# Moving the first expert block into the attention sweep, spacing scatters, and moving small work between engines in an attention and mixture-of-experts kernel

## What was changed

- Block 0's normalisation, transposes, the copy of the transposed rows and its gating are placed among the last steps of the sweep; the expert stage's wait for the down weights moves from its start to step 3.
- GpSimd executes pairs of tiny multiplies ("rest") between some scatters; the last four scatters of the sweep's rows, which stood after blocks 2, 5, 8 and 11, stand after blocks 2, 5, 18 and 22; the last batch group's ranking stands one step later.
- The router's part leaves its PSUM bank by ScalarE instead of VectorE, and VectorE's reading of that bank waits for it. Token numbers are written by GpSimd instead of VectorE. One of the two 32-row copies in the expert stage moves from VectorE to ScalarE.
- The eight padding stores stand in steps 6 to 11 instead of every sixth step from 10 to 52. The down weights' last two parts are placed in steps 16 and 20 of the sweep instead of 58 and 62; every second part loads its 32 different rows alone and takes the other 96 from its neighbour by a ScalarE copy, and the additions on GpSimd stand a step later.

```diff
-SUMS_AT = sorted([*range(TB * 2 + 3, B, TB), B - 6, B - 2])
+SUMS_AT = sorted([*range(TB * 2 + 3, B, TB), TB * 4, TB * 5])
 assert len(SUMS_AT) == 2 * E
+ADDED_AT = [t + 1 for t in SUMS_AT]
+ROWS_AT = [2, 5, 18, 22]
+RESTS_AT = [2, 3, 4, 5, 6, 7, 18, 22, 23]
+PADDED_AT = [6, 7, 8, 8, 9, 9, 10, 11]
+assert len(PADDED_AT) == E
 TICKS = 2 * NQ + 3
 TALLY, EARLY_TABLE = TB * BA + 4, TB * BA + 14
-RANKED, SHARED, COUNTED, SUMMED, TABLE, OVERLAP, SKIP = 1, 5, 7, 21, 25, 26, 30
+RANKED, SHARED, COUNTED, SUMMED, TABLE, OVERLAP, SKIP = 2, 5, 7, 21, 25, 26, 30
 RX, RC, RE = 11, 6, 16
 assert RC % 2 == 0
...
+        def down_rows(i):
+            return slice(0, P) if i % 2 == 0 else slice(KG, P)
...
-                if n % 6 == 4 and (n - 10) // 6 in range(E):
-                    at = (PADS + [NOWHERE])[(n - 10) // 6]
-                    if n == 10:
-                        sp.wait_ge(pad_set, 2)
-                    sp.dma_start(x1_rows[at:at + P, :], pad[:, D:ZW]).then_inc(padded[0], 16)
+                for i in range(E):
+                    if n == PADDED_AT[i]:
+                        at = (PADS + [NOWHERE])[i]
+                        if i == 0:
+                            sp.wait_ge(pad_set, 2)
+                        sp.dma_start(x1_rows[at:at + P, :], pad[:, D:ZW]).then_inc(padded[0], 16)
                 if n + 6 in SUMS_AT:
                     i = SUMS_AT.index(n + 6)
-                    sp.dma_start(dn_part(i).bitcast(F32), dn[:, i % 2, i // 2, :]).then_inc(dn_loaded, 16)
+                    if i % 2 == 0:
+                        sp.dma_start(dn_part(i).bitcast(F32), dn[:, i // 2, :]).then_inc(dn_loaded, 16)
+                    else:
+                        sp.dma_start(dn_part(i)[KG:P, :].bitcast(F32), dn_rest[:, i // 2, :]).then_inc(dn_loaded, 16)
...
+                if t == B:
+                    experts = {0: expert_at(0)}
+                    turn_h(0)
...
-            pe.wait_ge(dn_ready, 2 * E)
-            experts = {0: expert_at(0)}
             for t in range(TICKS):
                 turn, into, gated, back = (in_tick(t, i) for i in range(4))
-                if t == 1:
-
-                    pe.wait_ge(part_ready, B)
                 if t == 2:
                     pe.wait_ge(x1_ready, B - 1)
                 if t == 3:
                     pe.wait_ge(x1_ready, B)
-                if turn is not None:
+                    pe.wait_ge(dn_ready, 2 * E)
+                if t == 1:
+                    gate_up(into, experts[into])
+                    pe.wait_ge(part_ready, B)
+                if turn is not None and t >= 1:
                     turn_h(turn)
-                if into is not None:
+                if into is not None and t != 1:
                     gate_up(into, experts[into])
                 if t + 1 < 2 * NQ:
                     experts[t + 1] = expert_at(t + 1)
@@ -610,7 +628,15 @@
                 act.wait_ge(dn_loaded, 16 * (i + 1))
...
+                if i == 1:
+                    act.wait_ge(dn_hi_set, 1)
+                own = down_rows(i)
+                act.activation(dn_hi[own, i % 2, :].bitcast(F32R), dn_part(i)[own, :].bitcast(F32), ACT.Copy, scale=const_sb[own, SIGN:SIGN + 1]).then_inc(dn_hi_ready, 1)
+            def down_same(i):
+                act.wait_ge(dn_ready, i)
+                act.copy(dn_part(i)[0:KG, :], dn_part(i - 1)[0:KG, :].bitcast(F32)).then_inc(dn_low_left, 1)
...
+            def keep_part(n):
+                m, b = divmod(n, TB)
+                act.wait_ge(scores_done, n + 1)
+                act.activation(x_sb[:, n % RX, D:D + E], sc_ps[:, S:S + E], ACT.Copy, scale=std1[:, m % 2, b:b + 1]).then_inc(part_ready, 1)
...
+                if t == B:
+                    normalise(0)
                 if in_sweep(t, 2):
                     keep_pT(t - 2)
+                if in_sweep(t, 1):
+                    keep_part(t - 1)
                 if in_sweep(t, 2) and t % 2 == 0:
                     keep_prod((t - 2) // 2)
                 if t + 2 in SUMS_AT:
                     down_hi(SUMS_AT.index(t + 2))
                 if t in SUMS_AT:
-                    down_left(SUMS_AT.index(t))
+                    i = SUMS_AT.index(t)
+                    if i % 2 == 0:
+                        down_left(i)
+                    else:
+                        down_same(i)
                 if in_sweep(t, 0):
                     keep_xT(t)
                 if in_sweep(t, 1):
...
+                if t == B:
+                    keep_hT(0)
...
+                act.wait_ge(hi_ready, q + 1)
+                act.copy(ggT_a[KG:P, q % 2, :], ggT_a[0:Q, q % 2, :].bitcast(F32)).then_inc(again_hi, 1)
...
+                dve.wait_ge(part_ready, n + 1)
                 if n >= 2:
                     dve.wait_ge(prob_ready, n - 1)
                 dve.tensor_tensor_reduce(masked[:, n % 2, :], sc_ps[:, 0:S], zeros[:], -SCALE, 3e38, ALU.add, ALU.min,
                                          rowmin[:, n % 2, :]).then_inc(masked_ready, 1)
...
+            gated(0)
+            which_best(B - 1)
...
-                dve.tensor_copy(ggT_a[KG:P, q % 2, :], ggT_a[0:Q, q % 2, :].bitcast(F32))
-                dve.tensor_copy(ggT_b[KG:P, q % 2, :], ggT_a[2 * Q:KG, q % 2, :].bitcast(F32)).then_inc(again, 1)
+                dve.tensor_copy(ggT_b[KG:P, q % 2, :], ggT_a[2 * Q:KG, q % 2, :].bitcast(F32)).then_inc(again_lo, 1)
...
+            def number(m):
+                own = slice(TB * m % RE, TB * m % RE + TB)
+                pool.tensor_scalar(xe[:, own, TOKEN].bitcast(I32), const_sb[:, IDS:IDS + TB], float(TB * P * m), None, ALU.add).then_inc(token_ready, 1)
...
+                pool.wait_ge(dn_hi_ready, i + 1)
                 pool.tensor_tensor(dn_part(i), dn_part(i).bitcast(F32), dn_hi[:, i % 2, :], ALU.add).then_inc(dn_ready, 1)
+            def rest(i):
+                if i >= 1:
+                    pool.wait_ge(rested, 2 * i)
+                pool.tensor_tensor(pause[:, 1, :], pause[:, 0, :], pause[:, 0, :], ALU.mult).then_inc(rested, 1)
+                pool.wait_ge(rested, 2 * i + 1)
+                pool.tensor_tensor(pause[:, 0, :], pause[:, 1, :], pause[:, 1, :], ALU.mult).then_inc(rested, 1)
...
-                if t in SUMS_AT:
-                    down_parts(SUMS_AT.index(t))
+                if t in ADDED_AT:
+                    down_parts(ADDED_AT.index(t))
...
-            for n in range(SWEEP - 10, B - TB):
-                scatter_x1(n)
+            rests = iter(range(2 * len(RESTS_AT) + TB))
+            last = range(SWEEP - 10, B - TB)
+            scatter_x1(last[0])
+            rest(next(rests))
+            scatter_x1(last[1])
             norms(NB - 1)
+            number(NB - 1)
+            scatter_x1(last[2])
             gaps(NB - 1)
+            scatter_x1(last[3])
             turn_gaps(NB - 1)
             for q in range(2 * NQ):
                 scatter_block(q)
-                if q % 3 == 2 and q // 3 in range(TB):
-                    scatter_x1(B - TB + q // 3)
+                if q in RESTS_AT:
+                    rest(next(rests))
+                if q in ROWS_AT:
+                    scatter_x1(B - TB + ROWS_AT.index(q))
+                    rest(next(rests))
...
-    back = np.stack([np.concatenate([down[:Q], lora_b, lora_b, down[Q:], again], 0) for again in (down[:Q], down[Q:])], 1)
+    back = np.concatenate([down[:Q], lora_b, lora_b, down[Q:], down[:Q]], 0)
```

More of the change, by code:

```diff
@@ L93, with xattn_moe @@
 NCONST = PACK + len(GROUPS)
-def xattn_moe(nc, x, cc, mask, wg, dn, g, consts, out):
+def xattn_moe(nc, x, cc, mask, wg, dn, dn_rest, g, consts, out):
     with ExitStack() as stack:
@@ L130, in xattn_moe @@
         base = sb("base", [2 * E], BF16)
-        nhalf = sb("nhalf", [2, TB])
+        nhalf, pause = sb("nhalf", [2, TB]), sb("pause", [2, 2])
         pad, zeros = sb("pad", [ZW]), sb("zeros", [S])
@@ L191, in xattn_moe @@
         mask_loaded = sem("mask_loaded")
-        set_up, ones_set, pad_set, before_ready = sem("set_up"), sem("ones_set"), sem("pad_set"), sem("before_ready")
+        rested, set_up, ones_set, pad_set, before_ready = sem("rested"), sem("set_up"), sem("ones_set"), sem("pad_set"), sem("before_ready")
         st1_done, mv1_ready, early_step, norm_step, xn_ready = map(sem, ("st1_done", "mv1_ready", "early_step", "norm_step", "xn_ready"))
@@ L201, in xattn_moe @@
             sem, ("strips_done", "strips_ready", "prod_done", "prod_ready", "part_ready"))
-        after_set = sem("after_set")
+        after_set, dn_hi_set = sem("after_set"), sem("dn_hi_set")
         top_ready, which_ready, pair_ready, gap_step, turn_step, lexp_ready, hot_ready = map(
@@ L213, in xattn_moe @@
         row_left = [sem(f"row_left{i}") for i in range(RI)]
-        h_ready, hT_done, hT_ready, gu_done, th_ready, t1_ready, gg_ready, ggT_done, hi_ready, lo_ready, again, y_done, z_ready = map(
+        h_ready, hT_done, hT_ready, gu_done, th_ready, t1_ready, gg_ready, ggT_done, hi_ready, lo_ready, again_hi, again_lo, y_done, z_ready = map(
```

(87 more changed lines are left out.)

## The program it belongs to

```python
x = x + _L0_xattn_ref(_layernorm(x), ctx_2048, mask)      # per batch: softmax(x ctx^T / sqrt(512)) ctx
x = x + _L0_ffn_ref(_layernorm(x), G, gate_w, up_w, down_w, lora_A, lora_B)

def _L0_ffn_ref(x, G, gate_w, up_w, down_w, lora_A, lora_B):
    scores = softmax(x @ G)                                 # 8 experts
    value, indices = top_k(scores, 2)
    w = einsum('bsk,bske->bse', value, one_hot(indices, 8))
    gated = silu(einsum('bsh,efh->bsef', x, gate_w)) * einsum('bsh,efh->bsef', x, up_w)
    out = einsum('bsef,bse,ehf->bsh', gated, w, down_w)
    lr = einsum('bsh,erh->bser', x, lora_A)
    return out + einsum('bser,bse,ehr->bsh', lr, w, lora_B)
```

## Baseline

| | before |
|---|---|
| time, median of 3 runs | 508.13 us (507.87 to 509.74) |
| the profiled execution's own time | 509.01 us |
| span of the profile | 507.1 us |
| TensorE busy | 489.7 us (97%) |
| VectorE busy | 463.5 us (91%) |
| ScalarE busy | 343.3 us (68%) |
| GpSimd busy | 293.5 us (58%) |
| DMA, mean | 189.10 MB, 373 GB/s |

### One profiled run, no edit

How to read it: one execution, slowest core, us unless ns; L and a number is a source line. 1 busy time by engine, 2 the same in 40 slices (tenths; PEclk the granted TensorE clock), 3 DMA queues, 4 the chain that set the end, 5 groups by cost and what they waited for, 6 DMA issues and landing times.

```text
span 507.1 us, 16154 instructions
## 1 busy us (share of the span) xinstructions
PE 489.7 (97%) x4040; PEld 434.8 (86%) x4040; DVE 463.5 (91%) x1843; ACT 343.3 (68%) x927; POOL 293.5 (58%) x423
## 2 busy tenths in 40 slices
PE   8999999999999999899998999999999999999993
PEld 7888888888888887689987999898999999999992
DVE  5899999999999998799988999988999999999995
ACT  4777888878777788677776887777444444444441
POOL 4227776677768768856874445444445445445454
PEclk9999999999999999999999999999999999999997
DMA  8999999999999999999999999989999999999731
GB/s 312 400 338 326 405 404 399 407 408 387 412 406 400 403 338 322 384 376 413 411 415 373 400 406 383 315 322 381 416 413 416 417 416 416 416 413 413 315 151 70
DMA packets 65607, 189.10 MB, mean 373 GB/s; under 512 B 9582, under 2 KB 9710, under 8 KB 65520
## 3 DMA queue, kind: packets, MB, share of 16 engines
q1 hardware_dynamic: 44352, 120.20, 62.3%
q0 software_dynamic: 20800, 67.65, 33.6%
q10 hardware_dynamic: 368, 0.22, 0.2%
HBM read 114.04 MB, written 78.73 MB: 380 GB/s over the span
## 4 chain that ended last, share of the span: by engine, by line
PE 53%; DVE 5%; issue 3%; POOL 2%; ACT 1%; POOLq 0%; ACTq 0%; DVEq 0%
PE rd L519 13%; PE bank L519 12%; PE bank L497 11%; PE rd L535 6%; PE rd L536 6%; PE rd L526 3%; DVE z_own L1086 1%; PE bank L370 1%; DVE xe L797 1%; DVE ggT_a L1075 1%; DVE ggT_b L1076 0%; DVE t L1059 0%; POOL z_rows L1198 0%; POOL x_rows L1186 0%; DVE z_shared L1086 0%
## 5 line engine op out<-in xcount | busy, mean ns | idle before, releaser
L674 ACT COPY hT<-bank 128x512 f32<-128x512 f32 x140 | 82.0, 586 | 51.2 <-PE bank L497 50.3
L1186 POOL DMA_INDIRECT x_rows<-xe x64 | 64.8, 1012 | 41.0 <-DVE xe L797 22.6
L519 PE MATMUL bank<-wg_sb,hT 128*128 x560 | 80.3, 286 | 0.4 <-ACT hT L674 0.4
L519 PE MATMUL rd<-wg_sb,hT 128*128 x560 | 80.2, 286 | 0.0
L370 PE MATMUL bank<-cc_sb,xnT 128*128 128x136 f32 x512 | 80.1, 286 | 0.0
L519 PEld LDWEIGHTS bank<-wg_sb,hT 128*128 128x128 f32 x560 | 72.6, 190 | 0.6 <-issue 0.6
L519 PEld LDWEIGHTS rd<-wg_sb,hT 128*128 128x128 f32 x560 | 72.6, 190 | 0.1
L535 PE MATMUL rd<-dn_a,ggT_a 128*128 x140 | 67.1, 479 | 2.2 <-DVE ggT_b L1076 1.3
L370 PEld LDWEIGHTS bank<-cc_sb,xnT 128*128 128x128 f32 x512 | 68.4, 191 | 0.3
L1201 POOL DMA_INDIRECT out_x<-z_shared x41 | 39.9, 972 | 43.2 <-DVE z_shared L1086 39.0
L1086 DVE SCALAR_TENSOR_TENSOR z_shared<-rd,z_shared 128x512 f32<-128x512 f32 x77 | 57.7, 749 | 1.9 <-PE rd L536 0.2
(11 more groups left out here) (185 smaller groups left out, 1185.5 us busy)
## 6 DMA issues: line engine op xcount, KB each, us to landing
cc_sb<-in_cc SPq DMA_DIRECT2D x64, 532.0 KB, 7.4
z_shared<-z_rows SPq DMA_DIRECT2D x41, 516.0 KB, 15.1
x_sb<-in_x SPq DMA_DIRECT2D x64, 256.0 KB, 6.4
z_own<-z_rows SPq DMA_DIRECT2D x29, 516.0 KB, 14.7
z_shared<-x_rows SPq DMA_DIRECT2D x36, 260.0 KB, 9.5
z_own<-x_rows SPq DMA_DIRECT2D x34, 260.0 KB, 7.9
z_rows<-pad SPq DMA_DIRECT2D x8, 516.0 KB
wg_sb<-in_wg SPq DMA_DIRECT2D x8, 288.0 KB, 5.7
```

The costliest lines, as they stand in the source:

```text
L519: mm = pe.matmul(gu_ps[q % 2][:, 0:GU], hT[:, q % 2, k, :], wg_flat[:, bass.ds(at + k * GU, GU)], start=(k == 0), stop=(k == KD - 1))
L674: act.copy(hT[:, q % 2, :, :], hT_ps[q % 2][:].rearrange("p (k s) -> p k s", k=KD)).then_inc(hT_ready, 1)
L1186: pool.indirect_dma_start(out=x1_rows[:, :], out_offset=rows_at(row, ROW1), in_=row, in_offset=None, bounds_check=ROWS - 1, oob_is_err=Fal ...
```

## On the chip

New time over old: 1.0282, so slower.

The changed kernel takes 522.94 us (median of 10 runs, 520.34 to 531.23) against 508.63 us before (median of 10 runs, 507.87 to 509.98): 1.0282 times the time, 95% interval 1.025 to 1.0313. Two of the ten runs, 528.34 and 531.23 us, fell in a slower state of the chip, and the ratio leaves them out. It is slower by 2.8%, where 501.0 was forecast. The profiled execution took 525.76 us, 2.8 more than the median. Its trace lags by 3.1 us from the first block on: TensorE's granted clock was 0.50 from 9.1 to 15.9 us, which no trace of a later experiment has there.

What follows compares the result with a forecast made beforehand. The prediction took VectorE to set the sweep's pace, with TensorE the next limit, and TensorE to pace the expert steps. It summed 508.1 - 5 (sweep) - 2 (stages meeting) = 501.1 and predicted 501.0 us, range 494.5 to 508.0.

Steps and rivals of the forecast that it cites:

- the rests on GpSimd and the two later scatters may delay the second table's blocks a little: Expert steps: GpSimd's tiny multiplies and two scatters moved later might slightly delay blocks of the second table; no time assigned.
- 5 us for the routing part off VectorE: Sweep: the routing part occupies VectorE 0.14 us a block, 9.0 us over 64 blocks; about half given back, 5 us less.
- 2 us where the stages meet: Sweep to expert stage: with block 0's preparation inside the sweep, the first expert matmul closely follows the last readout, 2 us less.
- The rival named for the other side: Early steps: 2.1 MB of paddings starve loads, VectorE's new wait on ScalarE eats the rest, 511 us; slower had chance 0.12.
- ScalarE's load: Sweep: ScalarE takes on a fifth of a microsecond per step on top of 24.8 of 30 us busy, a reason for giving back gain.

## Afterwards

### Why the prediction was wrong

The prediction was 501.0 us in a range of 494.5 to 508.0: 5 us less in the sweep, because the routing part leaves VectorE, and 2 us less where the stages meet. The changed kernel takes 522.9 us, 2.8% more than before. The gains that the prediction counted are partly there. What it left out are waits for GpSimd, and they are the whole loss. Lags below are how much later the same VectorE instruction of a block starts than in the kernel before.

- **Main cause.** GpSimd's list, in order, was made late in two places. With the rests (the pairs of tiny multiplies between scatters) left out and the last scatters put back in their old order the kernel takes 512.7 us, with the additions of the down weights one step earlier 515.4, with both (below, the repaired kernel) 505.8, 17.1 us under the changed kernel and 0.9936 times the kernel before. Nothing else of the change was undone there. The additions, set a step later, kept ScalarE waiting 1.7 and 1.9 us in steps 17 and 21 of the sweep, and behind ScalarE's wait stood the copy that TensorE needs. ScalarE's work had one step of room behind the addition it waits for; in the kernel before it had six, and the down parts brought into steps 16 and 20 had already taken four. The rests and the interleaved scatters made ScalarE wait 2.9 us for the router's gaps and TensorE 1.6 and 2.6 us for two more small tables of GpSimd's, the second table and the lanes. With the rests alone left out the kernel took 516.8 us, so they are about 6 us of the 10.
- **What made some of the waits larger.** Behind three of these waits TensorE's granted clock was 0.50 for 3.4 us each, so that eight expert matmuls took 1.94 to 2.13 us instead of 1.15. The waits are the greater part: the fastest execution of the changed kernel, at 520.3 us, had a mean granted clock of 0.994, as the kernel before has (0.993 to 0.996 in seven executions), and was still 11.7 us slower than it.
- **The step that failed: "the rests on GpSimd and the two later scatters may delay the second table's blocks a little".** The risk was seen, priced at nothing, and looked for in the wrong place: ScalarE and TensorE did not wait for loads of blocks but for the small tables that GpSimd computes between scatters, 10.2 us with all that followed. The later additions, 7.6 us, were not weighed at all. GpSimd is 58% busy in the kernel before, the changed one and (59%) the repaired one, so its busy share gave no warning. What does is the list: how soon each result is wanted, and how much stands ahead of it.
- **The mis-sized term: 5 us for the routing part off VectorE.** It rested on reading VectorE's 29.7 of 30 us busy as the pace. In the repaired kernel, with the part put back on VectorE, the time was 508.4 instead of 505.8 us with overlapping intervals, so the term is 0 to 2.5 us. The traces show a gain of 2.6 us at the end of the sweep, of which 0.2 us are left at the last expert block. In the changed kernel even the sweep's gain is hidden by the late additions: between blocks 24 and 48 four steps took 12.34 us before, 12.26 in the changed kernel and 12.07 in the repaired one, and 12.32 there with the part put back. TensorE was as full as VectorE in the stretch that the prediction rested on (29.76 of 30 us). And the busy time is a union of instructions that overlap (0.22 us long, the next starts after 0.14): VectorE still had 29.4 of 30 us busy with the part gone. That work taken away only lets them overlap less is a reading, not shown. The Trainium skill, page "Trainium Kernel Development and Optimization", section Performance Expectations, calls matmul busy time a bad metric for how close a kernel is to roofline, because matmuls are pipelined; here VectorE's busy time told as little of the pace of the sweep.
- **The term that held at its place and not to the end: 2 us where the stages meet.** The first expert matmul follows the last readout by 0.45 instead of 2.65 us, and the lag behind the kernel before falls by 1.5 us between the last sweep block and the first expert block; with both repairs it falls by 1.4 us. But in the repaired kernel 1.0 us of that is lost again by expert block 2, where ScalarE waits 1.0 us for the gaps and VectorE, behind it, 1.4 us for ScalarE. The whole repaired kernel is 1.2 us ahead of the one before at the last sweep block and 2.1 us at the last expert block.
- **The rival named for the other side (paddings starving the early loads, 511 us)** had the right direction and the wrong mechanism: with the paddings early and both repairs of GpSimd's list the kernel lags by 0.3 us or less between blocks 4 and 16.
- **ScalarE's load** was a fair fear and not the cause: with the routing part and the 32-row copy put back on VectorE the kernel took 532.1 us, and the repaired kernel, 0.9936 times the one before (0.9918 to 0.9954), has ScalarE at the same 400 us busy.

Open stays why moving the routing part and the 32-row copy back to VectorE costs 9 us in the expert stage, why the sweep's gain is lost in the expert stage of the repaired kernel, and how much of the repaired kernel's 3 us over the one before is due to the fewer bytes of down weights.

### What to carry to other kernels

An engine with low busy time can set the end when its list is in order and others wait for small results in it: before moving or adding anything there, list what each result is wanted for and how many steps of room its wait had; here two edits that each looked harmless took six steps down to one. A wait on a helper engine reaches TensorE when a copy for TensorE stands behind it, and costs more than its length where the granted clock falls after it. To find such losses, follow the same instruction block by block through both traces; here most of the difference came in steps, and each of those named its wait.

### What the runs showed of the hardware

- A scatter issued by GpSimd started 0.30 us after a scatter before it when nothing held it up, 0.14 to 0.17 us after an addition of 1.28 us, and 0.68 us after a pair of rests (scatters of the sweep's rows). Behind other small operations of 0.2 to 0.3 us it was anything from 0.16 to 0.71 us. So a pair of small operations between two scatters (0.21 and 0.19 us) makes their distance 2.3 us (220.03 to 222.37 us) instead of 1.3: spreading scatters by small operations costs a full microsecond of the list each.
- The half-speed stretches of TensorE in the changed kernel followed idle times of 1.71, 2.30 and 2.63 us and lasted 3.4 us; behind idle times of 1.52 us (ended at 64.88 us) and 1.55 us (ended at 275.26 us) the granted clock stayed at 1.00. So an idle time had two prices in the same kernel, 1.7 us apart (an estimate: 3.4 us at half speed).
- The length of the idle time alone did not decide it. With the additions a step earlier one of 1.58 us (ended at 265.86 us) had 0.50 behind it, from 267.5 us on; with the rests left out, and with the old order of the scatters too, the idle times of 1.72 and 1.71 us in the sweep (ended at 76.80 and 76.73 us) had none.
